# An adaLN block: repeated waits left out, the last 42 rows of W2 packed, gates multiplied into weights, the second norm's shift on VectorE, two of four scalings on ScalarE in the early tiles

## What was changed

`after` and `claim` now go through `wait`, which leaves a wait out when the engine has already waited for that count, or for a later step of the same producing engine. Of W2's last 42 rows two copies are loaded, at partitions 0 and 64; the low part of those rows of the hidden layer is written to partitions 64 to 105 of the high buffer, so two matmuls take the place of three. GATE_A is multiplied into WOA, GATE_B into the second layer's W2, and `add_b2` of layer 1 takes the gate and x1 along; `a_x1` goes from GpSimd to VectorE in place of `a_gate`, and `finish` is gone. The second norm is now two operations of VectorE in place of one of VectorE and two of GpSimd. In tiles 0 to 7 `share1` and `share3` stand in ScalarE's list, in tiles 8 to 15 in GpSimd's as before. `ORDER` and `BANK` are written anew for all engines (not shown here).

```diff
-LOADS_OF = {"k": 1, "q": 1, "v": 1, "wo": 4, "w1_0": 2, "w1_1": 2, "nw": 2}
+LOADS_OF = {"k": 1, "q": 1, "v": 1, "wo": 4, "w1_0": 2, "w1_1": 2, "nw": 3}
...
+WITHIN = ("rotate_q", "f_hid_high", "f_hid_low", "f_gelu0", "f_gelu1", "f_gelu2")
+RAISES = {"rotate_q": ["add_q_done"]}
+
+
+def places():
+
+    at = {}
+    for engine in ("PE", "ACT", "DVE", "POOL"):
+        for place, (step, n) in enumerate(tiles_in_order(engine)):
+            keys = [f"{FILLS[step][-1]}_filled"] if step in FILLS else []
+            for name in keys + RAISES.get(step, []) + ([f"{step}_done"] if step in SIGNALS and step not in WITHIN else []):
+                at[name, n + 1] = (engine, place)
+    return at
+
+
+PLACE = places()
...
+        waited, reached = {}, {}
+
+        def wait(eng, signal, count):
+
+            if waited.get((eng, signal.name), 0) >= count:
+                return
+            waited[eng, signal.name] = count
+            producer, place = PLACE.get((signal.name, count), (None, 0))
+            if producer is not None:
+                if reached.get((eng, producer), -1) > place:
+                    return
+                reached[eng, producer] = place
+            eng.wait_ge(signal, count)
+
         def after(eng, signal, tile, back=0):
 
             if tile.n + 1 - back > 0:
-                eng.wait_ge(signal, tile.n + 1 - back)
+                wait(eng, signal, tile.n + 1 - back)
 
         def claim(pe, tile, key):
 
             if BEFORE[key, tile.n] is not None:
                 old, n = BEFORE[key, tile.n]
-                pe.wait_ge(done[DRAINED_BY[old]], n + 1)
+                wait(pe, done[DRAINED_BY[old]], n + 1)
...
-                    load(to[0:LAST, HC - 1], w2[l, FULL:HID], pieces_loaded)
+                    for half in range(2):
+                        load(to[half * LD:half * LD + LAST, HC - 1], w2[l, FULL:HID], pieces_loaded)
...
-                    sp.wait_ge(done["finish"], 2 * tile.t + 2)
+                    after(sp, done["add_f"], tile)
...
-                    pe.wait_ge(rows_loaded, 16 * ROW_LOADS)
+                    pe.wait_ge(gated_weights, 1)
...
-                def hid_ready(m):
-
-                    if m % 2 == 0:
+                claim(pe, tile, "nw")
+                own = slice(tile.n % 2 * P, (tile.n % 2 + 1) * P)
+                for m in range(HC):
+                    if m % 2 == 0 and tile.n % 2 == 0:
                         pe.wait_ge(done["f_hid_low"], tile.n // 2 * (HC // 2) + m // 2 + 1)
-
-                own = slice(tile.n % 2 * P, (tile.n % 2 + 1) * P)
-                rows = [slice(0, P if m < HC - 1 else LAST) for m in range(HC)]
-                project_split(tile, "nw", [[part[rows[m], m, own] for part in hid] for m in range(HC)],
-                              [[part[rows[m], m] for part in W2] for m in range(HC)], D, hid_ready)
+                    for a, b in ((0, 0), (0, 1), (1, 0)) if m < HC - 1 else ((0, 0), (0, 1)):
+                        mm = nc.tensor.matmul(held(tile, "nw")[:, 0:D], hid[a][:, m, own], W2[b][:, m], start=(m == 0 and a == b),
+                                              stop=(m == HC - 1 and b == 1))
+                mm.then_inc(filled["nw"], 1)
...
+                if tile.n == DEPTH * len(PIECES) - 1:
+                    act.wait_ge(gated_weights, 2)
...
+                else:
+                    copy(hid[0][:, HC - 1].rearrange("p (a t) -> p a t", a=2), ZERO[:].unsqueeze(1).to_broadcast((P, 2, P))).then_inc(hid_cleared, 1)
                 for g in range(HC // 2):
                     after(act, done[f"f_gate{g}"], pair)
-                    two = slice(2 * g, 2 * g + 2)
-                    copy(hid[0][:, two], gated_hid[:, two]).then_inc(done["f_hid_high"], 1)
+                    if g < HC // 2 - 1:
+                        ins = copy(hid[0][:, 2 * g:2 * g + 2], gated_hid[:, 2 * g:2 * g + 2])
+                    else:
+                        copy(hid[0][:, 2 * g], gated_hid[:, 2 * g])
+                        act.wait_ge(hid_cleared, 1)
+                        ins = copy(hid[0][0:LAST, HC - 1], gated_hid[0:LAST, HC - 1])
+                    ins.then_inc(done["f_hid_high"], 1)
...
+            def share(p, tile):
+                after(act, done[f"invert{p}"], tile)
+                for k, h in enumerate(heads_of(p)):
+                    rows = flat(pr[p][:, 2 * k:2 * k + 2])
+                    ins = nc.scalar.activation(rows, rows, ACT.Copy, scale=share_of[:, h:h + 1])
+                ins.then_inc(done[f"share{p}"], 1)
...
-            def a_gate(tile):
+            def a_x1(tile):
                 after(dve, filled["awo"], tile)
-                after(dve, done["a_x1"], tile, back=1)
-                V.tensor_tensor(gated[:], held(tile, "awo")[:, 0:D], GATE_A, ALU.mult).then_inc(done["a_gate"], 1)
+                after(dve, done["a_pre"], tile)
+                V.tensor_tensor(x1[tile.t][:], X[tile.t][:], held(tile, "awo")[:, 0:D], ALU.add).then_inc(done["a_x1"], 1)
 
             def a_stats2(tile):
                 after(dve, done["a_x1"], tile)
                 moments_of(tile, 1, x1[tile.t][:])
 
             def a_norm2(tile):
+                dve.wait_ge(done["a_keep_rows"], 1)
+                after(dve, done["a_meanvar2"], tile)
+                V.scalar_tensor_tensor(out=X[tile.t][:], in0=x1[tile.t][:], scalar=a_meanvar[1][:, 0:1], in1=SCALE_B,
+                                       op0=ALU.subtract, op1=ALU.mult).then_inc(done["a_norm2"], 1)
+
+            def a_mod(tile):
+                after(dve, done["a_norm2"], tile)
                 after(dve, done["a_root2"], tile)
-                V.tensor_scalar(X[tile.t][:], x1[tile.t][:], a_meanvar[1][:, 0:1], a_rstd[1][:], ALU.subtract,
-                                ALU.mult).then_inc(done["a_norm2"], 1)
+                V.scalar_tensor_tensor(out=X[tile.t][:], in0=X[tile.t][:], scalar=a_rstd[1][:], in1=SHIFT_B,
+                                       op0=ALU.mult, op1=ALU.add).then_inc(done["a_mod"], 1)
...
-                    two = slice(2 * g, 2 * g + 2)
-                    V.tensor_tensor(hid[1][:, two], gated_hid[:, two], hid[0][:, two].bitcast(F32), ALU.subtract).then_inc(done["f_hid_low"], 1)
+                    own = slice(2 * g, 2 * g + 2 if g < HC // 2 - 1 else HC - 1)
+                    ins = V.tensor_tensor(hid[1][:, own], gated_hid[:, own], hid[0][:, own].bitcast(F32), ALU.subtract)
+                    if g == HC // 2 - 1:
+                        ins = V.tensor_tensor(hid[0][LD:LD + LAST, HC - 1], gated_hid[0:LAST, HC - 1], hid[0][0:LAST, HC - 1].bitcast(F32),
+                                              ALU.subtract)
+                    ins.then_inc(done["f_hid_low"], 1)
...
-            def a_x1(tile):
-                after(pool, done["a_gate"], tile)
-                after(pool, done["a_pre"], tile)
-                G.tensor_tensor(x1[tile.t][:], gated[:], X[tile.t][:], ALU.add).then_inc(done["a_x1"], 1)
-
-            def a_mod(tile):
-                after(pool, done["a_norm2"], tile)
-                G.tensor_tensor(X[tile.t][:], X[tile.t][:], SCALE_B, ALU.mult).then_inc(done["a_scaled"], 1)
-                after(pool, done["a_scaled"], tile)
-                G.tensor_tensor(X[tile.t][:], X[tile.t][:], SHIFT_B, ALU.add).then_inc(done["a_mod"], 1)
+            def a_scale_wo(tile):
+                pool.wait_ge(rows_loaded, 16 * ROW_LOADS)
+                pool.wait_ge(done["a_keep_rows"], 1)
+                G.tensor_tensor(WOA[:], WOA[:], GATE_A.unsqueeze(1).to_broadcast((P, KC, D)), ALU.mult).then_inc(gated_weights, 1)
...
-                G.tensor_tensor(X[tile.t][:], X[tile.t][:], B2[:, tile.l * D:(tile.l + 1) * D], ALU.add).then_inc(done["add_b2"], 1)
-
-            def finish(tile):
-                if tile.l == DEPTH - 1:
-                    after(pool, done["add_f"], tile)
-                    G.tensor_tensor(X[tile.t][:], X[tile.t][:], GATE_B, ALU.mult).then_inc(done["finish"], 1)
-                    pool.wait_ge(done["finish"], 2 * tile.t + 1)
-                    G.tensor_tensor(X[tile.t][:], X[tile.t][:], x1[tile.t][:], ALU.add).then_inc(done["finish"], 1)
+                if tile.l < DEPTH - 1:
+                    G.tensor_tensor(X[tile.t][:], X[tile.t][:], B2[:, tile.l * D:(tile.l + 1) * D], ALU.add).then_inc(done["add_b2"], 1)
+                else:
+
+                    G.tensor_tensor(X[tile.t][:], X[tile.t][:], B2[:, tile.l * D:(tile.l + 1) * D], ALU.add).then_inc(done["added"], 1)
+                    pool.wait_ge(done["added"], 2 * tile.t + 1)
+                    G.tensor_tensor(X[tile.t][:], X[tile.t][:], GATE_B, ALU.mult).then_inc(done["added"], 1)
+                    pool.wait_ge(done["added"], 2 * tile.t + 2)
+                    G.tensor_tensor(X[tile.t][:], X[tile.t][:], x1[tile.t][:], ALU.add).then_inc(done["add_b2"], 1)
+
+            def w_scale(tile):
+
+                pool.wait_ge(pieces_loaded, 16 * DEPTH * sum(LOADS_OF.values()))
+                raw = piece("nw", 0)[1]
```

(32 more changed lines are left out.)

## What the kernel has to compute

```python
# x: (8, 1024, 256); mod = silu(c) @ wmod, in six rows of 256 per sequence
sa, ca, ga, sb, cb, gb = ...
h = layernorm(x) * (1 + ca) + sa
x1 = x + ga * linear_attn(h)              # 16 heads of 16, causal, out @ Wo.T + bo
h = layernorm(x1) * (1 + cb) + sb
for l in range(2):                        # the local stack: ffn(h)
    t = shift_token(h)                    # the upper 128 channels come from the token before
    q, k, v = split(t @ wqkv[l])          # 8 heads of 64
    q, k = rotary_xpos(l2norm(q) * qs, l2norm(k) * ks)
    p = softmax(q @ k.T)                  # windows of 128 queries, 256 keys
    h = h + (p @ v) @ wo[l]
    t = layernorm(shift_token(h)) * lg + lb
    a, g = split(t @ w1[l] + b1[l])       # 682 each
    h = h + (a * gelu(g)) @ w2[l] + b2[l]
return x1 + gb * h
```

## The kernel as it stood

| | |
|---|---|
| time, median of 3 runs | 447.79 us (446.09 to 448.14) |
| the profiled execution's own time | 448.53 us |
| its span, the slowest of 8 cores | 446.7 us (440.4 to 446.7) |
| TensorE matmuls, busy | 403.5 us (90%), 3426 instructions |
| GpSimd, busy | 320.1 us (72%), 331 instructions |
| VectorE, busy | 307.1 us (69%), 973 instructions |
| ScalarE, busy | 278.1 us (62%), 677 instructions |
| chain that ended last, by engine | TensorE 70%, GpSimd 7%, ScalarE 5%, VectorE 5%, issue 5%, DMA 4% |

### Its profile

One profiled execution on the slowest core, in us unless ns is written; L12 is line 12 of the kernel. 1 busy time (PEld: TensorE's weight loads), 2 busy tenths in 40 slices (PEclk: granted clock), 3 DMA queues, 4 the chain that ended last, 5 costly groups with the idle time before them and its releaser, 6 DMA issues.

```text
span 446.7 us, 10231 instructions; the slowest of 8 cores (440.4 to 446.7 us)
## 1 busy us (share of the span) xinstructions
PE 403.5 (90%) x3426; PEld 330.4 (74%) x3426; DVE 307.1 (69%) x973; ACT 278.1 (62%) x677; POOL 320.1 (72%) x331
## 2 busy tenths in 40 slices
PE   1888789969999999999999999999999999996776
PEld 1544557756777788888989888877798778885675
DVE  2288886766878796786677586788958697545230
ACT  3335463557667574868795578497778577864330
POOL 3028999999799988888965667987973859516322
PEclk9998989979999999999999999999999999999885
DMA  7760110020122000300110112010000000000100
GB/s 152 250 188 1 50 47 27 23 63 6 61 63 55 7 3 2 105 9 2 54 48 7 33 33 94 26 65 7 7 8 1 8 7 14 8 7 0 55 12 23
DMA packets 15555, 18.24 MB, mean 41 GB/s; under 512 B 4044, under 2 KB 11664, under 8 KB 15248
## 3 DMA queue, kind: packets, MB, share of 16 engines
q1 hardware_dynamic: 15504, 17.59, 13.8%
HBM read 15.48 MB, written 1.05 MB: 37 GB/s over the span
## 4 chain that ended last, share of the span: by engine, by line
PE 70%; POOL 7%; ACT 5%; DVE 5%; issue 5%; DMA 4%; SPq 2%; POOLq 0%; DVEq 0%; ACTq 0%
PE bank L559 26%; PE bank L758 11%; PE bank L566 11%; PE bank L734 6%; PE bank L717 5%; PE bank L550 4%; DMA BA<-in_ba 2%; PE bank L651 2%; PE bank L634 1%; DMA xs<-X 1%; POOL WKQV_low L1330 1%; SPq L533 1%; DMA xs<-ZERO 1%; PE bank L684 1%; POOL sm L1304 1%
## 5 line engine op out<-in xcount | busy, mean ns | idle before, releaser
L1354 POOL TENSOR_TENSOR probs<-probs,share_of 128x512 f32<-128x512 f32 x64 | 66.4, 1048 | 34.6 <-DVE share_of L1182 34.5
L918 ACT ACTIVATE probs<-probs,negmax 128x256 f32<-128x256 f32 x128 | 63.6, 501 | 14.7 <-DVE negmax L1172 14.5
L1341 POOL TENSOR_TENSOR rnorm<-clamped,HALF 128x8 f32<-128x8 f32 x32 | 53.7, 1682 | 4.0 <-DVE clamped L1159 3.6
L758 PE MATMUL bank<-zT_high,W_high 128*128 128x256 f32 x176 | 49.8, 283 | 0.0
L758 PE MATMUL bank<-zT_low,W_high 128*128 128x256 f32 x176 | 48.8, 277 | 0.0
L758 PE MATMUL bank<-zT_high,W_low 128*128 128x256 f32 x176 | 48.8, 277 | 0.0
L1172 DVE CUSTOM_DVE_ANT_0 probs<-bank,MASK 128x256 f32<-128x256 f32 x112 | 42.1, 421 | 3.2 <-issue 3.2
L559 PE MATMUL bank<-WKQV_high,xT_high 128*128 128x512 f32 x96 | 42.8, 446 | 0.8 <-DVE negmax L1172 0.5
L566 PE MATMUL bank<-IDENT,probs 128*128 128x128 f32 x256 | 38.4, 280 | 4.2 <-POOL probs L1354 2.3
L559 PE MATMUL bank<-WKQV_low,xT_high 128*128 128x512 f32 x96 | 38.1, 397 | 0.0
L559 PE MATMUL bank<-WKQV_high,xT_low 128*128 128x512 f32 x96 | 38.1, 397 | 0.0
(11 more groups left out here) (173 smaller groups left out, 1195.9 us busy)
## 6 DMA issues: line engine op xcount, KB each, us to landing
staged<-in_w SPq DMA_DIRECT2D x6, 640.0 KB
staged<-in_wqkv SPq DMA_DIRECT2D x6, 512.0 KB
ROT<-in_rotary SPq DMA_DIRECT2D x2, 1024.0 KB, 8.7
X<-in_x SPq DMA_DIRECT2D x8, 128.0 KB, 5.5
staged<-in_wo SPq DMA_DIRECT2D x8, 128.0 KB
out_x<-X SPq DMA_DIRECT2D x8, 128.0 KB, 1.7
xs<-X SPq DMA_DIRECT2D x16, 56.0 KB, 1.9
WA<-in_waT SPq DMA_DIRECT2D x1, 512.0 KB, 6.4
```

What stands on the lines that cost most here:

```text
L758: mm = nc.tensor.matmul(held(pair, key)[:, k * 2 * P:(k + 1) * 2 * P], W1[a][:, c, at:at + P], zT[b][:, c], start=(c == 0 and i == 0), sto ...
L918: ins = nc.scalar.activation(rows, rows, ACT.Exp, scale=-1.0, bias=negmax[:, h:h + 1], accum_out=den[:, h:h + 1])
L1341: G.tensor_tensor(rnorm[q][:], clamped[q][:], HALF[:].to_broadcast((P, LH)), ALU.pow).then_inc(done[f"root_{key}"], 1)
L1354: G.tensor_tensor(probs, probs, share_of[:, h:h + 3:2].unsqueeze(2).to_broadcast((P, 2, 2 * WINDOW)), ALU.mult).then_inc(done[f"share{b}"], 1)
```

## Timing with the edit

The edit saved 6.2% of the run time.

The changed kernel took 420.56 us (median of 4 runs, three of them 419.4 to 420.7) against 447.97 us of the kernel before on the same chip. The ratio is 0.9384, 95% interval 0.9341 to 0.9427: 27 us faster where I had forecast 11.

The account below looks back on a forecast made before the run. TensorE, busy 90% of the span, was taken to bound the kernel, with GpSimd full early. Terms 6 + 2.1 + 1.5 + 1.5 = 11.1 us, taken from 447.8, gave 436.7 us, range 430 to 443.5.

Parts of the forecast that it names:

- the early relief: Between 30 and 100 us, taking work off full GpSimd was to win 6 us of TensorE's 13 us idle time.
- about half: Share of the 34 us of work taken from GpSimd that was said to fall before 100 us.
- the other engines queue behind GpSimd: Claim that GpSimd is full from 30 to 100 us, working 25.5 and 38.5 us, and holds up the others.
- the strongest way to end slower: Moved work and newly placed steps and banks delay TensorE's inputs mid-kernel by over 11 us, for 452 us; slower given 0.03.
- Late relief hardly: Claim that work taken off GpSimd late in the kernel would hardly shorten the total time; no size given.
- Packing, 2.1 us: One matmul of 18 fewer per tile, 16 in all, all on TensorE's path: 2.1 us won.
- The end, 1.5 us: At the kernel's end, gate multiplication and x1 addition, two GpSimd operations at 0.72 us, leave the path: 1.5 us won.
- the scaling of WOA: One operation of 512 columns added to GpSimd's work, estimated at 1.4 us.
- Left-out waits, 1.5 us, a guess: Repeated waits left out shorten TensorE's changes of step; given 1.5 us, with no profile row to price it.

## Afterwards

### Why the prediction was wrong

The prediction named the right direction, and gave 11.1 us (436.7 us) where 27.4 were measured.

**Main cause.** The gain comes from work moved off GpSimd and the engines' lists and PSUM banks written anew for it, together. The same work (packing, gates in the weights, norm and x1 on VectorE, waits left out, all scalings on GpSimd) took 449.6 us in the old lists and banks, as much as the kernel before, and 426.3 us in the new ones: 23.3 us by the order alone. The old work in the new lists and banks took 456.3 us, 8 us slower than the kernel before. Neither half gained anything alone. Which engine's list, that of the loads among them, or whether the banks do most was not separated.

**The step that failed: the early relief, "I count 6 us of that as won".** The prediction took the idle time of TensorE between 30 and 100 us (13 us) as the most that could be won early, and half of it as likely. In fact the linear attention ended 15 us earlier (last output at 165 us for 180). The bound was wrong because busy time is not pace: TensorE did 532 matmuls for 443 in these 70 us with only 5.6 us more of busy time, and 23% more columns. Part of that is the clock: the granted clock there was 0.94 and 0.90 on the slowest core, and is 1.00 now. Clock alone is not the whole: the cores nearest to full clock, 440.4 us at 0.992 before and 414.9 us at 0.992 after, are still 25.5 us apart. And relief as such was not worth 6 us either, but nothing: with GpSimd relieved by 10 us in the old order (54.0 us busy for 64.0), TensorE did 427 matmuls and the time was 449.6 us.

Two readings behind the 6 us were off as well. Of the 34 us taken from GpSimd, "about half" was to fall before 100 us; in the trace of the kernel before only 2 of the 16 scalings start before then, 4 of the 8 additions into x1 and 8 of the 16 halves of the modulation, together 10.8 us. And that the other engines queue behind GpSimd holds for a part of the stretch: the chain that ended last runs through GpSimd almost alone from 41 to 63 us, and then through TensorE, VectorE and ScalarE. Of TensorE's waits from 30 to 200 us in the kernel before the three longest are these, and only one is for GpSimd:

```profile
PE bank L717 <- ACT qT L789: 3.1, 2, 2.2
PE bank L566 <- DVE qn L1091: 2.7, 3, 1.6
PE bank L683 <- POOL X L1316: 2.2, 1, 2.2
```

So GpSimd at 96% from 60 to 100 us was not by itself the bound.

**The new order was priced only as a danger.** The prediction named it as the strongest way to end slower and gave it no term in the sum. With the old work it is a loss (8 us); with the new work it is nearly the whole gain (23.3 us, before the scalings move to ScalarE).

**"Late relief hardly".** The prediction counted no gain late in the kernel beyond packing and the end. Missed too: between the last turn of x and the last output projection added, the changed kernel needs 82 us for 89, at a granted clock of 1.00 in both, although TensorE was 96% to 99% busy there before up to 400 us. In the old order the same stretch took 90 us with the new work as well.

**What the moved parts are worth in the new order**, each undone by itself: gate, x1 and norm as before 433.7 us (13.1 us more), every wait executed 428.3 us (7.7), the two scalings back on GpSimd 426.3 us (5.7, with some 4 us of doubt). With the first TensorE waited 5.5 us for X from GpSimd between 30 and 200 us, with the last 3.4 us for scaled probabilities. By the ratios, each to the kernel before on its own chip, these are 12.2, 8.5 and 6.3 us.

**Packing, 2.1 us.** Two matmuls for three in each tile's last 42 rows: the 16 matmuls are gone and the last narrowing has 34 for 36. No run isolates it. Its pace in the body is 17 matmuls in 2.20 us, 0.129 each, so 14 x 0.129 + 2 x 0.171 = 2.1 us still stands as an estimate. In the last narrowing 3.1 us were won, most of them because the spacing fell from 0.248 to 0.171 us with the clock, not by the two matmuls.

**The end, 1.5 us.** Two GpSimd operations gone behind the last addition. Right: from the end of the last addition to the end of the span 3.7 us before, 2.2 after.

**What the sum left out.** GpSimd also multiplies the second layer's W2 by its gate, one operation of 3.49 us at 303 us; the prediction had only the scaling of WOA (1.4 us estimated, 1.28 measured). No run shows what this cost the end.

**Left-out waits, 1.5 us, a guess.** Alone they gave 1.4 us (446.5 us, ratio 0.9968). In the changed kernel, with the new lists, they are worth 7.7 us: with all waits kept the eight cores took 418.4 to 426.4 us for 412.5 to 417.7. On core 3 (418.4 us, clock 0.996) the distances of matmuls with further waits between them sum to only 1.6 us more; where the rest comes from stays open.

### What to carry to other kernels

Here each engine runs a written list. Taking work off the engine at 96% gained nothing until the lists were written anew (449.6 us, then 426.3), and the lists written for the lighter load lost on the heavier one (456.3). So price such a change as one thing: look at what the moved step releases (here the X by which each tile enters the next block), and give the re-ordering a term of its own, with a wide range upward.

Don't bound a gain by TensorE's idle time. Count the matmuls of a stretch: 98.4% busy with 936 matmuls and 99.7% with 977 in 100 us are 4% apart in matmuls and 6% in columns.
